# Routing a mixture of experts 512 tokens at a time inside the router, with expert columns ordered by batch, and the value bias folded into the output bias

## What was changed

Softmax, top 2, places and one-hot matrices are computed for 4 tiles (512 tokens) at a time, on the chunk before the one that the router is in. TensorE turns z's tiles between the router's products, and ScalarE writes them back in place into `xh`; it turns a chunk's combination weights there too. Behind the router stand 16 gathers of 4 products each, with the last chunk's routing put between them. An expert's column is now `batch * 10 + place`, so a tile's store becomes 5 or 10 DMAs on each queue in place of 2, of the same bytes in all. The reads of x for the output are issued one expert earlier, and the destinations of the output stores are loaded into registers ahead of all waits. In the attention, bv is multiplied by Wo once and added to bo, so ScalarE and VectorE each handle the attention output in one instruction instead of two, and VectorE makes q's low part ahead of it. Some buffers move. The diff, cut to its core:

```diff
-MOE_W = ((13, 14), (12, 0))
+MOE_W = ((13, 14), (10, 0))
...
+        dtmp, dtmp2 = (misc[:, lo:lo + 4 * SLOTS].rearrange("p (t s) -> p t s", t=4) for lo in (256, 576))
+        d01 = misc[:, 2560:5120].bitcast(F16).rearrange("p (t e b n) -> p t e b n", t=NP, e=NE, b=2)
+        dsc = misc[:, 5120:5440].bitcast(F16).rearrange("p (h t s) -> p h t s", h=2, t=4)
...
+        turn_ps = ps[:, 7, :].bitcast(F16)
+
+        def z_pair(c, pair):
+
+            return xh[:, :, :, ds(c * 512 + pair * 256, 256)].rearrange("p h k n -> p (h k) n")
+
+        def xe_pair(part, t):
+
+            return xe[:, part].rearrange("p k (e c) -> p k e c", e=NE)[:, :, :, t * 2 * CAP:(t + 1) * 2 * CAP]
+
+        def dp(part, t):
+
+            return ps[:, 2 * (t % 3) + part, 0:KC * 2 * SLOTS].rearrange("p (k e c) -> p k e c", k=KC, e=NE)
...
-            wait = (s["slot_oh"], 3) if e == 1 else (s["m_out"], 2 * (e - 1))
+            wait = (s["l_mm"], 8) if e == 1 else (s["m_out"], 2 * (e - 1))
...
-            slot = e * CAP + 2 * t + h
-            for j in range(2):
-                lo = h * 64 + j * 32
-                queue.dma_start(ebf[j][slot:slot + 1, :, :], eo[lo:lo + 32, t % 4, :, :].rearrange("p h n -> p (h n)")
-                                ).then_inc(s[f"{stored}{t % 4}"], 16)
+            for n in range(h, CAP, 2):
+                slot, row0 = e * CAP + n, (n - t * 128) % CAP
+                first, rows = (t * 128 + row0) // CAP, len(range(row0, 128, CAP))
+                last = first + rows
+                for j in range(2):
+                    b0, b1 = max(first, j * 32), min(last, j * 32 + 32)
+                    if b0 < b1:
+                        at0 = row0 + (b0 - first) * CAP
+                        queue.dma_start(ebf[j][slot:slot + 1, b0 - j * 32:b1 - j * 32, :],
+                                        eo[at0:at0 + (b1 - b0 - 1) * CAP + 1:CAP, t % 4, :, :].rearrange("p h n -> p (h n)")
+                                        ).then_inc(s[f"{stored}{t % 4}"], 16)
+
+        EO_DMAS = tuple(CAP // 2 * (2 if t == 2 else 1) for t in range(5))
+
+        def out_stores(queue, stored, first):
+
+            places = [(q, n) for q in range(NP // 8) for n in range(first, 16, 3)]
+            batch = [queue.value_load(tbl[0:1, T_PERM + q * 16 + n:T_PERM + q * 16 + n + 1], min_val=0, max_val=B - 1)
+                     for q, n in places]
+            for (q, n), b in zip(places, batch):
+                u = n // 2
+                queue.wait_ge(s["fin"], q * 8 + (u + 1))
+                queue.dma_start(a["out"][ds(b, 1)].rearrange("b p (k n) -> p (b k) n", k=KC),
+                                yo[:, u, n % 2, :, :]).then_inc(s[f"{stored}{u // 2}"], 16)
...
+            def x1_back(q):
+                pool.dma_start(x1f[q], x1_d[:, :, q * 1024:(q + 1) * 1024]).then_inc(s[f"x1_in{q}"], 16)
...
-                if e == NE - 1:
-                    for q in range(4):
-                        if q == 0:
-                            pool.wait_ge(s["w_ready"], len(loads))
-                        if q == 2:
-                            pool.wait_ge(s["m_out"], 2 * (NE - 1))
-                        pool.dma_start(x1f[q], x1_d[:, :, q * 1024:(q + 1) * 1024]).then_inc(s[f"x1_in{q}"], 16)
+                if e == NE - 2:
+                    pool.wait_ge(s["w_ready"], len(loads))
+                    x1_back(0)
+                    x1_back(1)
                 for t in range(5):
+                    if e == NE - 2 and t == 3:
+                        pool.wait_ge(s["m_out"], 2 * (NE - 1))
+                        x1_back(2)
+                        x1_back(3)
...
+            for m in range(2):
+                for wp in range(2):
+                    col = (m * 2 + wp) * 2
+                    for k in range(KC):
+                        mm(ps[:, 6, col:col + 2], w16(ATTN_W, wp, (3 * KC + k) * D + m * 128), bv2[:, k, :],
+                           start=(k == 0), stop=(k == KC - 1))
...
+            def positions(c):
+
+                pe.wait_ge(s["oh"], c + 1)
+                mm(ps[:, 6, 64:64 + 4 * NE], upperb[:, :], oh16.rearrange("p t e -> p (t e)"), start=True,
+                   stop=True).then_inc(s["pos_mm"], 1)
+
+            def turn_z(c, pair):
+
+                if pair == 1:
+                    pe.wait_ge(s["zt"], c * 2 + 1)
+                elif not isinstance(c, int) or c > 1:
+                    pe.wait_ge(s["ct"], c - 1)
+                for j in range(2):
+                    for h in range(2):
+                        for k in range(KC):
+                            c0 = ((h * KC + k) * 2 + j) * 128
+                            last = nc.tensor.transpose(turn_ps[:, c0:c0 + 128],
+                                                       xh[:, h, k, ds(c * 512 + (pair * 2 + j) * 128, 128)], ident16[:, :])
+                last.then_inc(s["zt_mm"], 1)
+
+            def turn_weights(c, zt):
+
+                pe.wait_ge(s["zt"], zt)
+                pe.wait_ge(s["slot_oh"], c * 3 + 3)
+                for h in range(2):
+                    for t in range(4):
+                        last = nc.tensor.transpose(turn_ps[0:SLOTS, (h * 4 + t) * 128:(h * 4 + t + 1) * 128],
+                                                   dsc[:, h, t, :], ident16[:, :])
+                last.then_inc(s["ct_mm"], 1)
 
             def router(c, previous):
                 pe.wait_ge(s["z_lo"], c * 2 + 2)
@@ -926,70 +973,49 @@
                     router_out(c - 1)
                 for fo in range(FC):
                     router_mid(c, fo)
+                    if fo == 1:
+                        turn_z(c, 0)
+                    if fo == 3:
+                        turn_z(c, 1)
+                    if previous and fo == 4:
+                        positions(c - 1)
+                    if previous and fo == 6:
+                        turn_weights(c - 1, c * 2 + 2)
...
+            def gather(t):
+                if t >= 3:
+                    pe.wait_ge(s["xe_hi"], t - 2)
+                    pe.wait_ge(s["xe_lo"], t - 2)
+                                  xh[:, h, k, t * 128:(t + 1) * 128], d01[:, t].rearrange("p e b n -> p (e b n)"),
+                                  start=True, stop=True)
...
+            pe.wait_ge(s["d01"], 7)
+            for t in range(NP):
+                gather(t)
+                if t == 6:
+                    positions(7)
+                if t == 10:
+                    turn_weights(7, 16)
+                    pe.wait_ge(s["d01"], 8)
...
-                for m in range(KC):
-                    last = fn(oh_[:, 0, m, :], o_f[:, m, :], ACT.Identity, bias=ab[:, 2, m:m + 1])
-                last.then_inc(s["o_hi"], 1)
+                fn(oh_[:, 0, :, :], o_f, ACT.Copy).then_inc(s["o_hi"], 1)
...
+            def turned_z(c, pair):
+                act.wait_ge(s["zt_mm"], c * 2 + (pair + 1))
+                fn(z_pair(c, pair), turn_ps.rearrange("p (h n) -> p h n", h=2 * KC), ACT.Copy).then_inc(s["zt"], 1)
+
+            def soft(c):
+                act.wait_ge(s["soft_sub"], c + 4)
+                fn(score, score, ACT.Exp).then_inc(s["soft_exp"], 1)
+
+            def one_hots(c):
+                act.wait_ge(s["slot_oh"], c * 3 + 1)
+                for b in range(2):
+                    last = fn(d01[:, ds(c * 4, 4), :, b, :].rearrange("p t e n -> p (t e) n"),
+                              dtmp.rearrange("p t (e n) -> p (t e) n", n=CAP), ACT.Copy, scale=half_mask[:, b:b + 1])
+                last.then_inc(s["d01"], 1)
+
...
             def router(c, fresh, more):
                 for st in range(16):
                     rhidden(c, st, fresh)
                     if more and st in (8, 11):
                         z_parts(c * 2 + (2 if st == 8 else 3), 0 if st == 8 else 1)
+                    if not fresh and st == 8:
+                        soft(c - 1)
+                    if st in (9, 12):
+                        turned_z(c, int(st == 12))
+                    if not fresh and st == 13:
+                        one_hots(c - 1)
+                    if not fresh and st == 14:
+                        turned_weights(c - 1)
...
+                act.wait_ge(s["dp_mm"], t + 1)
+                fn(xe_pair(0, t), dp(0, t), ACT.Copy).then_inc(s["xe_hi"], 1)
+
+            soft(7)
+            for t in range(NP):
+                gather(t)
+                if t == 7:
+                    one_hots(7)
+                if t == 10:
+                    turned_weights(7)
...
+                link(v.tensor_copy(bv2[:, :, 0], ab[:, 2, :]))
+                v.tensor_tensor(bv2[:, :, 1], ab[:, 2, :], bv2[:, :, 0], ALU.subtract)
...
+            dve.wait_ge(s["qk_mm"], 1)
+            link(v.reduce_sum(bv_sum, ps[:, 6, 0:8].rearrange("p (m n) -> p m n", m=2), AX.X))
+            v.scalar_tensor_tensor(ab[:, 3, :], bv_sum, 1 / (SQ * SA), ab[:, 3, :], ALU.mult, ALU.add)
...
+                if i + 1 < NA:
+                    qk_low(i + 1, 0, qh)
                 if 0 <= i - 2 < NA:
```

(180 more changed lines are left out.)

88 lines of the change are left out of this document (34 added, 54 removed).

## The program it belongs to

```python
# attention
v = (x @ Wv.T + bv); out = softmax(q k^T / 4, causal) @ v
x = x + out @ Wo.T + bo
# mixture of experts: B, T, C, E, H = 64, 64, 256, 8, 1024; k = 2; capacity = int(T / E * 1.25) = 10
h = relu(z @ rW1 + rb1); h = relu(h @ rW2 + rb2)
scales = softmax(h @ rW3 + rb3)
topk_scales, topk_experts = top_k(scales, 2)
e_flat = topk_experts.reshape(B, T * k)
onehot = one_hot(e_flat, E)
pos_excl = cumsum(onehot, axis=1) - onehot          # place of a token within its batch and expert
pos = take_along_axis(pos_excl, e_flat)
keep = pos < capacity
dispatched[e_flat, b_idx, pos] = z where keep       # 8 experts x 64 batches x 10 places
hh = relu(dispatched @ eW1 + eb1)
eout = hh @ eW2 + eb2
out = sum over k of topk_scales * eout[e_flat, b_idx, pos] where keep
x = x + out
```

## Where the time went without the edit

| what | value |
| --- | --- |
| median of 3 runs | 2545.57 us |
| the profiled execution's own time | 2548.03 us |
| its span | 2546.5 us |
| mean granted TensorE clock over the span | 0.957 |
| PE busy (matmul) | 2368.0 us, 93% |
| DVE busy | 1209.9 us, 48% |
| ACT busy | 1100.2 us, 43% |
| POOL busy | 169.7 us, 7% |

### Its profile

How to read it: one execution, slowest core, us unless ns; L and a number is a source line. 1 busy time by engine, 2 the same in 40 slices (tenths; PEclk the granted TensorE clock), 3 DMA queues, 4 the chain that set the end, 5 groups by cost and what they waited for, 6 DMA issues and landing times.

```text
span 2546.5 us, 51783 instructions
## 1 busy us (share of the span) xinstructions
PE 2368.0 (93%) x18863; PEld 1561.2 (61%) x18880; DVE 1209.9 (48%) x2301; ACT 1100.2 (43%) x2097; POOL 169.7 (7%) x240
## 2 busy tenths in 40 slices
PE   6999999996888899999999999997999999589994
PEld 2444688885777444444447888884444444367774
DVE  5553455447988442332323333334343443685553
ACT  3553455444666342332323333332334433487761
POOL 0000000004332000000000000000000000002222
PEclk9999999998999899999999999997999999669996
DMA  3330111002332230120101000002111110017655
GB/s 117 100 99 33 46 50 50 17 23 69 93 86 69 89 115 33 50 74 25 58 25 42 29 13 12 13 12 71 50 50 33 33 33 0 1 50 93 92 79 120
DMA packets 139501, 136.80 MB, mean 54 GB/s; under 512 B 75872, under 2 KB 121952, under 8 KB 132960
## 3 DMA queue, kind: packets, MB, share of 16 engines
q1 hardware_dynamic: 125440, 76.93, 11.8%
q0 software_dynamic: 10896, 55.58, 8.0%
q10 hardware_dynamic: 3024, 2.36, 0.3%
HBM read 90.80 MB, written 34.60 MB: 49 GB/s over the span
## 4 chain that ended last, share of the span: by engine, by line
PE 82%; DVE 5%; ACT 4%; DMA 3%; issue 3%; SPq 2%; POOL 1%; POOLq 0%; DVEq 0%; ACTq 0%
PE ps L653 30%; PE ps L670 24%; PE ps L902 13%; PE ps L1013 3%; PE ps L1001 3%; PE ps L891 3%; DMA arena<-arena 1%; PE ps L735 1%; DMA arena<-misc 1%; ACT misc L1161 1%; PE ps L767 1%; ACT arena L1160 1%; SPq L466 1%; SPq L530 1%; PE ps L916 1%
## 5 line engine op out<-in xcount | busy, mean ns | idle before, releaser
L653 PE MATMUL ps<-xh,arena 128*128 (+1 forms) x5376 | 907.5, 312 | 18.3 <-DVE xh L1403 10.4
L670 PE MATMUL ps<-misc,arena 128*128 128x256 f16 (+1 forms) x4128 | 727.5, 313 | 10.4 <-DVE misc L1471 7.4
L653 PEld LDWEIGHTS ps<-xh,arena 128*128 (+1 forms) x5376 | 527.5, 98 | 289.4 <-issue 25.9
L670 PEld LDWEIGHTS ps<-misc,arena 128*128 (+1 forms) x4128 | 403.2, 98 | 224.3 <-issue 10.5
L1475 DVE SCALAR_TENSOR_TENSOR misc<-ps,misc 128x256 f16<-128x256 f32 (+1 forms) x480 | 254.9, 531 | 542.1 <-ACT misc L1093 541.2
L1093 ACT ACTIVATE misc<-ps 128x256 f16<-128x256 f32 (+1 forms) x480 | 225.0, 469 | 552.8 <-PE ps L653 552.8
L902 PE MATMUL ps<-arena 128*128 128x512 f16 x1536 | 332.8, 379 | 0.0
L902 PEld LDWEIGHTS ps<-arena 128*128 128x128 f16 x1536 | 149.8, 98 | 179.5
L1686 DVE TENSOR_TENSOR arena<-misc,arena 128x512 f16<-128x512 f32 x128 | 88.6, 692 | 253.7 <-ACT arena L1231 253.7
L1469 DVE TENSOR_TENSOR arena<-ps,misc 128x256 f32<-128x256 f32 (+1 forms) x208 | 105.2, 506 | 145.9 <-ACT misc L1089 144.9
L1230 ACT ACTIVATE misc<-ps,bias 128x512 f32<-128x512 f32 x128 | 87.8, 686 | 187.1 <-PE ps L902 181.2
(11 more groups left out here) (235 smaller groups left out, 2033.1 us busy)
## 6 DMA issues: line engine op xcount, KB each, us to landing
wstage<-in_m_w POOLq DMA_DIRECT2D x16, 1024.0 KB, 5.2
arena<-src_d SPq DMA_DIRECT2D x64, 256.0 KB, 3.7
src_d<-misc SPq DMA_DIRECT2D x24, 512.0 KB, 3.1
wstage<-in_c_wi POOLq DMA_DIRECT2D x6, 1024.0 KB, 5.7
wstage<-in_r_w POOLq DMA_DIRECT2D x5, 1024.0 KB, 5.3
cexp_d<-misc SPq DMA_DIRECT2D x18, 256.0 KB, 2.5
src_d<-misc SPq DMA_DIRECT2D x18, 256.0 KB, 2.5
cshare_d<-misc SPq DMA_DIRECT2D x8, 512.0 KB, 3.1
```

The source lines that it names most:

```text
L653: last = mm(ps[:, bank, col:col + p.n], weight(off, half, g, wp, k * F + f * 128), xh[:, xp, k, ds(start, p.n)], start=(k == 0 and n == 0) ...
L670: last = mm(ps[:, 4 + 2 * half + m, 0:p.n], weight(place[0], half, 2 if p.gated else 1, wp, f * D + m * 128), hid[:, st % 4, hp, 0:p.n], s ...
```

## Measured

The kernel now needs 1.8% less time.

The kernel takes 2498.89 us after the change (median of 4 runs, 2495.63 to 2501.61) against 2544.88 us: a ratio of 0.9822, 95% interval 0.9806 to 0.9838. It is 46 us faster. The profiled execution's span is 2494.0 us, 52.5 us under that of before. That is more than the 46 us of the medians because the profiled execution of before, 2548.03 us, is slower than its median, and that of after, 2495.63 us, is the fastest of its four.

A forecast was written before the change was run, and what follows sets the result against it. It took TensorE to bound the router and experts, but not between and behind them. Savings of 58 - 13 + 15 + 5 + 4 = 69 us gave a forecast of 2477 us, range 2460 to 2500.

The forecast's parts named there:

- stretch behind the router: Between router and experts: one chunk's routing and 16 evictions an engine remain, 25 us instead of 83, 58 us saved.
- router, for the turns: In the router: TensorE gets 24 more turns a chunk, 1.7 us each chunk, 13 us lost over 8 chunks.
- experts: The experts' stage should keep its 216 us, as the stores on POOL fit under an expert's 27 us.
- wait behind the experts: Before the combination: reading x one expert earlier clears the queues; of 28 us some 13 remain, 15 saved.
- output: In the output stage: destinations loaded ahead let the stores be issued faster, 5 us saved.
- attention: In the attention: one short instruction saved on each of two engines in 16 chunks, say 4 us.
- 16 gathers at 0.8 us an eviction: Behind the router: 16 evacuations on each of ScalarE and VectorE at 0.8 us, plus about 10 us for routing.
- 30 stores an expert at 0.5 us each are 15 us on POOL: In the experts' stage: the stores' issue on POOL, 15 us, stays under the 27 us of an expert.
- The 28 us of wait that I read: Behind the experts, before the combination starts: 28 us pass, of which one store takes 18.75 us to land.
- The case against: Experts' stage: three times as many, smaller stores cost three times as much, 395 us, 179 more, ending near 2655; held unlikely.

## Review

### Why the prediction held at the edge of its range, and which of its terms were wrong

**The main cause.** The kernel became 46 us faster (2544.88 to 2498.89) because the stretch between the router's last product and the experts' first shrank from 81.5 to 20.1 us. Two parts of the change make that, and neither does it alone. The length of this stretch in four kernels:

| | expert columns by place | expert columns by batch |
| --- | --- | --- |
| routing behind the router | 81.5 us | 65.2 us |
| routing inside the router | 52.4 us | 20.1 us |

With only the routing moved the kernel took 2531.77 us, with only the columns reordered 2541.67 us, which is no change. Moving the routing takes seven eighths of the work on 4096 tokens and all of z's turns (transposes) away. What stays are the evictions of the gathers, the instructions that move gathered columns from PSUM to SBUF, and one chunk's routing. With columns by place the evictions write 2-byte numbers 128 bytes apart: 46.5 us of VectorE and 46.7 of ScalarE, and 46.7 and 46.9 with each cut in two. With columns by batch, 20 neighbours are written in a run, and the same data takes 13.6 and 12.3 us, a factor of 3.4 and 3.8. The Trainium skill, page "SBUF — State Buffer", section "Door 1: The DMA port swizzle (why `[64,N]` ≈ `[32,N]`)", says that SBUF has lines of 16 bytes, that a 2-byte type can be strided within 8 elements for free, and that each access that crosses to a new line costs. The trace agrees in direction, with these two factors; no run here has a step inside a line.

**What was forecast and what came.** The forecast was 2477 us, in a range from 2460 to 2500. The measured 2498.89 us lies 1.1 us inside it, and two of its four runs (2501.56 and 2501.61) lie outside, so the range was held with luck. Of the 69 us of gain forecast, 46 came:

| term | forecast, us | in the profiles, us |
| --- | --- | --- |
| stretch behind the router | 58 saved | 61.4 saved |
| router, for the turns | 13 lost | 11.0 lost |
| experts | unchanged | 5.1 lost |
| wait behind the experts | 15 saved | 1.7 saved |
| output | 5 saved | 5.1 lost |
| attention | 4 saved | 10.6 saved, all that lies ahead of the router |

**The stretch behind the router was right by errors that cancel.** I took 16 gathers at 0.8 us an eviction, and 10 us for the last chunk's routing. There are 32 gathers, as the counts of the profile say, and with columns by batch an eviction takes 0.43 us (13.6 us for 32), so the product came out right; the routing keeps VectorE busy for 4.9 us. The 0.8 us was a guess from a pair of evictions half as wide, of which 1.15 us lie on the chain of waits; the pair kept VectorE busy for 1.58 us (50.6 us for 32). Making one instruction of the pair saves nothing with columns by place: 46.5 against 46.7 us for all. I never priced the order of columns, though 50.6 of the 78 us that VectorE was busy in this stretch before were these evictions. Had it stayed by place, an eviction would have taken 1.45 us (46.5 us for 32) and the stretch 52 us instead of my 25, as in the kernel with only the routing moved.

**The router's price was right.** TensorE was busy for 11.1 us more, and the stretch is 11.0 us longer. ScalarE and VectorE had the room, with 197 and 195 us of work in 442.

**The attention's 4 us were of the right size at best.** The router began 10.6 us earlier in the two profiles compared. By the medians of three profiles with the old attention and five with the new one it is 7 us (1755.5 and 1748.3). From the first to the last product of probabilities and values, the three took 215.6 to 220.5 us and the five 208.9 to 211.4. Whether the shorter instructions or the new order on VectorE does it was not separated.

**The experts unchanged, and 15 us saved in the wait behind them: both wrong.** The failing step is "30 stores an expert at 0.5 us each are 15 us on POOL": I priced GpSimd's queue, which had room. SyncE needs 0.76 us for each of these stores and 0.05 between them, 24 us of an expert's 29. An expert's first three tiles, with 20 of its 30 stores, come within 4 us, so SyncE ends late and ScalarE waits for the output buffers of the next expert, four times for 3.7 to 5.1 us. The experts took 5.1 us longer, and the wait behind them 15.6 us instead of 17.3. With one in five of SyncE's stores given to GpSimd, and nothing else changed, the kernel took 2484.58 us, experts 223.4 and wait 10.7 us. The 28 us of wait that I read were not all wait: they begin at 2484, and the experts' last product ended at 2495.2, so TensorE still worked for 9.15 us of them and 17.3 were left to save from. Whether the early read of x helped is not shown, as no run changes it alone. With few stores and late reads, experts and wait together took 243.9 and 248.7 us, with few stores and early reads 244.2 and 243.5.

**The output, 5 us saved, was wrong in sign: 34.0 became 39.1 us.** Loading 24 destinations ahead of all stores takes SyncE 14.1 us. With few expert stores it starts early enough to hide, and the stretch is 27.1 us; behind the late expert stores it holds the first output stores up. With the loads put beside their stores again it was 35.7 us. Another 5 us come from GpSimd's sequencer at the end of the program, which took 10.0 us to drain where it took 5.0 before.

**The case against, three times the stores for three times the DMA time and 2655 us in all, was wrong at its root.** The DMA share of the experts' stage fell from 0.64 to 0.31 with three times as many stores. It is the sequencer that paid for the number here, not the DMA engines.

### What to carry to other kernels

When a layout is chosen for the step that writes it, for the step that reads it and for the DMA that moves it, price all three: here neighbours in the eviction were worth 32 us, and the smaller stores that came with them cost 15. Price the issue time of every queue by its own rows, the slowest first, and compare it with the period of the stage; room on one queue says nothing about the other. Cut a wait at the last product ahead of it, or work is counted as waiting. And check how often a loop runs against the counts in the profile: I had half of it.

### What the runs showed of the hardware

- Evicting 32 tiles of 320 numbers a partition from PSUM to SBUF took 46.5 us on VectorE with a step of 128 bytes between 2-byte numbers and 13.6 us with runs of 20; on ScalarE 46.7 and 12.3 us. VectorE's instructions of 320 numbers a partition from SBUF to SBUF took 0.49 us in both kernels. ScalarE and VectorE wrote at the same time in all these runs; whether one alone would be faster was not tried.
- SyncE's issue of one SBUF-to-SBUF store of 6 to 13 rows took 0.76 us (median). The store of 32 rows took 0.50 or 0.59, by its destination. GpSimd needs 0.50 us for either. So a smaller store is not cheaper to issue. The small ones also read every tenth partition where the large ones read neighbours; which of the two makes them dearer on SyncE was not tried. The line and issuing engine, then duration min/median/max in ns, and where the trace has it the landing in us; the kernel after, then before:

```profile
L373 SPq DMA_DIRECT2D xh<-misc x120: 698/762/1401, 2226.1 to 2443.7; - x120
L373 SPq DMA_DIRECT2D arena<-misc x120: 688/762/1596, 2235.3 to 2452.5; - x120
L373 POOL DMA_DIRECT2D xh<-misc x120: 497/499/532, 2226.4 to 2438.7; - x120
DMA to landing us min/median/max: 1.6/2.0/7.4
```

```profile
L367 SPq DMA_DIRECT2D xh<-misc x40: 502/503/819, 2289.9 to 2506.0; - x40
L367 SPq DMA_DIRECT2D arena<-misc x40: 578/592/3706, 2290.6 to 2506.6; - x40
DMA to landing us min/median/max: 4.8/10.6/19.8
```

- The small stores land in 2.0 us (median, GpSimd's; the trace has no landing of SyncE's) and the large ones in 10.3 on GpSimd and 10.6 on SyncE, for the same bytes in all. The small ones of a tile go to 10 partitions and the large ones to 2; that this is the reason was not tried. The Trainium skill, page "DMA: Bandwidth & Descriptors", section "Issuing engines are not separate DMA queues", says that issuing from several engines only saves the sequencer's time, which is usually small next to the DMA itself. Here it was not small: 0.76 us of issue on SyncE beside 2.0 us to landing, and moving a fifth of one queue's stores to the other was worth 14 us.
- The drain of GpSimd's sequencer at the end of the program took 10.0 us with the small stores and 5.0 before; the span ends with it. It was 9.8 us with only the columns reordered, and 5.1 with columns by place and the large stores in the kernel after. The kernel after, then before:

```profile
L76 POOLq DRAIN  x1: 10032/10032/10032, 2483.8 to 2483.8; - x1
```

```profile
L76 POOLq DRAIN  x1: 4995/4995/4995, 2541.2 to 2541.2; - x1
```

With even more stores on GpSimd, one in five of SyncE's moved there, it was 8.4 us, so it doesn't simply follow their number.
- TensorE's granted clock was 0.50 through the long stretch behind the router before, the 1.2 GHz level, with TensorE busy for 46.83 of 81.50 us, and 0.77 on average in the short one after, with 15.57 of 20.10. The first 18 expert products took 5.83 us before, at a granted clock of 0.50, and 3.08 us after, at 1.00.
